# The rest of the first attention layer: three chunks joined inside attention's last blocks, the fourth in the layers' first two slots

## The edit

The phase of its own is gone. Its work is written once, as functions for one chunk at a time (`joining`), and called in two places. Chunks 0 to 2 are joined inside the last blocks of the first attention: each has seven pieces on TensorE, placed behind chosen steps once the last row maxima are done (`join_steps`), and VectorE and GpSimd do the rest after their own last work of that phase. VectorE now makes the copies that ScalarE made, and applies the second norm that ScalarE applied. Chunk 3 is joined inside the first two slots of the layers, with the memory of PSUM and SBUF that the later stages don't use yet. The outputs are kept in `o_early` and `o_last` in place of `o_all`. The last turn of maxima may be placed one block earlier. The weights of projection and the tables of the layers are loaded during block 9 of the attention, the scales and the output weights at the start of the layers, and the zeroing of four tiles moves to GpSimd's start of the layers. What is removed with the phase is the code printed above for it.

```diff
 
 
+
+            rden = sb(f"{name}_rden", [P, 4, HEADS1])
+            (raw_full, r_made, raw_free, back_full, back_free, a_full, a_normed, x1_made, y_rows, t_full, y_turned) = (
+                sem(f"{name}_{x}") for x in ("raw_full", "r_made", "raw_free", "back_full", "back_free", "a_full",
+                                             "a_normed", "x1_made", "y_rows", "t_full", "y_turned"))
+            stats1, power1, apply1, _, _ = group_norm(f"{name}_ln1", sb)
+            stats2, power2, apply2, _, _ = group_norm(f"{name}_ln2", sb)
+
+            def heads(t):
+                return raw[t % 2].rearrange("p (h r) -> p h r", r=32)
+
+            def turn_heads(pe, t):
+                n = t // 4 - first
+                if t % 4 >= 2:
+                    pe.wait_ge(raw_free, t - 4 * first - 1)
+                elif n >= 1:
+                    pe.wait_ge(a_normed, n)
+                for q in range(QUADS):
+                    last = pe.transpose(raw[t % 2][:, q * P:(q + 1) * P], heads_of(q, t), ident[:])
+                last.then_inc(raw_full, 1)
+
+            def turn_back(pe, t):
+                n = t // 4 - first
+                pe.wait_ge(raw_free, t - 4 * first + 1)
+                if t % 4 == 0 and n >= 1:
+                    pe.wait_ge(y_turned, n)
+                pe.transpose(back[:, t % 4 * P:(t % 4 + 1) * P], o_rows[t % 4], ident[:]).then_inc(back_full, 1)
+
+            def project_heads(pe, n):
+                pe.wait_ge(back_free, n - first + 1)
+                for k in range(4):
+                    last = pe.matmul(att[:, k * P:(k + 1) * P], o_t[:, k * P:(k + 1) * P], wproj_t[:], start=True, stop=True)
+                last.then_inc(a_full, 1)
+
+            def turn_rows(pe, n):
+                pe.wait_ge(y_rows, n - first + 1)
+                for k in range(4):
+                    last = pe.transpose(turned_rows[:, k * P:(k + 1) * P], rows_of(n)[k], ident[:])
+                last.then_inc(t_full, 1)
+
+            def divide_pair(v, t):
+                for u in (t, t + 1):
+                    v.wait_ge(raw_full, u - 4 * first + 1)
+                    v.reciprocal(rden[:, u % 4, :], heads(u)[:, :, DK]).then_inc(r_made, 1)
+                for u in (t, t + 1):
+                    v.wait_ge(r_made, u - 4 * first + 1)
+                    if u // 4 > first:
+                        v.wait_ge(back_full, u - 4 * first - 3)
+                    v.tensor_tensor(o_rows[u % 4].rearrange("p (h d) -> p h d", h=HEADS1), heads(u)[:, :, 0:DK],
+                                    rden[:, u % 4, :].unsqueeze(2).broadcast_to([P, HEADS1, DK]),
+                                    ALU.mult).then_inc(raw_free, 1)
+
+            def take_back(v, n):
+                v.wait_ge(back_full, 4 * (n - first + 1))
+                if n > first:
+                    v.wait_ge(a_full, n - first)
+                v.tensor_copy(o_t, back).then_inc(back_free, 1)
+
+            def first_norm(v, n):
+                v.wait_ge(a_full, n - first + 1)
+                stats1(v, n - first, tiles_of(att))
+
+            def add_normed(v, n):
+                apply1(v, n - first, rows_of(n), tiles_of(att)).then_inc(a_normed, 1)
+                v.wait_ge(a_normed, n - first + 1)
+                for k in range(4):
+                    last = v.tensor_tensor(xin[:, 4 * n + k, :], xin[:, 4 * n + k, :], rows_of(n)[k], ALU.add)
+                last.then_inc(x1_made, 1)
+                v.wait_ge(x1_made, n - first + 1)
+                stats2(v, n - first, xin_tiles(n))
+
+            def second_rows(v, n):
+                apply2(v, n - first, rows_of(n), xin_tiles(n)).then_inc(y_rows, 1)
+
+            def take_rows(v, n):
+                v.wait_ge(t_full, n - first + 1)
+                return v.tensor_copy(Y[:, 1 + n * BANK:1 + (n + 1) * BANK], turned_rows)
+
+            return (turn_heads, turn_back, project_heads, turn_rows, divide_pair, take_back, first_norm, add_normed,
+                    second_rows, take_rows, power1, power2, y_turned)
+
...
+        EARLY = T // BANK - 1
         o_stack = ExitStack()
-        o_all = right(o_stack)("o_all", [P, QUADS, T])
-        with ExitStack() as ctx:
+        o_last = right(o_stack)("o_last", [P, QUADS, BANK])
+
...
             sb = right(ctx)
...
+            (turn_heads, turn_back, project_heads, turn_rows, divide_pair, take_back, first_norm, add_normed,
+             second_rows, take_rows, join_power1, join_power2, y_turned) = joining(
+                "join", sb, sem1, 0, lambda q, t: o_early[:, q, t * P:(t + 1) * P], [sc_bank[0][:], sc_bank[1][:]],
+                sc_bank[2][:], sc_bank[0][:], sc_bank[2][:], [o_rows[:, k, :] for k in range(4)], o_t[:], yrow_tiles)
+            passing_sb = right(passing)
+            w_rows = passing_sb("w_rows", [P, 4, P])
...
-                                waiting = turn in made and turn <= b + 1 and max(now, begins) > made[turn] + 700
+                                waiting = turn in made and turn <= max(b + 1, BLOCKS - 1 if b == BLOCKS - 3 else 0) and max(now, begins) > made[turn] + 700
...
-                            if turn in made and turn <= b + 1 and turn < BLOCKS:
-                                if late or max(now, begins) > made[turn] + 700:
+                            if turn in made and turn <= max(b + 1, BLOCKS - 1 if b == BLOCKS - 3 else 0) and turn < BLOCKS:
+                                if late or max(now, begins) > max(made[turn] + 700, freed[-SC] + 200):
...
+
+
+            JOIN_FROM = 2 + max(steps_before(b) + j for places in (unit_places, turn_places) for (b, j, _), it in places.items()
+                                if not isinstance(it, range) or len(it))
+            join_steps = {}
+            for n in range(EARLY):
+                for k, after in enumerate((0, 1, 2, 3, 4, 5, 10)):
+                    join_steps.setdefault(JOIN_FROM + 11 * n + after, []).append((n, k))
+            assert max(join_steps) < steps_before(BLOCKS)
...
+
+                    def load_layers():
+
+                        sp.wait_ge(turn_full, NG + 1)
+                        sp.wait_ge(v_full, NG)
+                        sp.wait_ge(r2_made, NQK)
+                        for u in range(NQK):
+                            sp.wait_ge(parts_stored[u], 16 * (1 if u % 2 else PARTS))
+                        for p in range(3):
+                            cols = slice(p * INNER, (p + 1) * INNER)
+                            sp.dma_start(wqkv_sb[:, cols], wqkv[0, :, cols]).then_inc(layer_loaded[p], 16)
+                        sp.dma_start(rot[:], rot_tables.rearrange("(n p) (k d) -> p n k d", p=P, k=4)).then_inc(consts_loaded, 16)
+                        sp.dma_start(halo_col[:], halo_factor).then_inc(consts_loaded, 16)
+                        sp.dma_start(wmask_f[:], window_mask).then_inc(consts_loaded, 16)
...
                             load_keys(b // 2)
+                        if b == 8:
+                            load_layers()
...
+                    for n in range(EARLY):
+                        join_power1(g, n)
+                        join_power2(g, n)
...
+                    v.memset(Y[:, 0:1], 0.0)
+                    for n in range(EARLY):
+                        divide_pair(v, 4 * n)
+                        divide_pair(v, 4 * n + 2)
+                        take_back(v, n)
+                        first_norm(v, n)
+                        add_normed(v, n)
+                        second_rows(v, n)
+                        take_rows(v, n).then_inc(y_turned, 1)
...
                         mm.then_inc(pv_done, 1)
 
+                    def join(n, k):
+                        if k == 0:
+                            if n == 0:
+                                pe.wait_ge(sc_free, len(ALL_UNITS))
+                                pe.wait_ge(m_copied, BLOCKS)
+                            pe.wait_ge(o_free, QUADS * (n + 1))
+                            turn_heads(pe, 4 * n)
+                            turn_heads(pe, 4 * n + 1)
+                        elif k <= 4:
+                            turn_back(pe, 4 * n + k - 1)
+                            if k <= 2:
+                                turn_heads(pe, 4 * n + k + 1)
+                        elif k == 5:
+                            project_heads(pe, n)
+                        else:
+                            turn_rows(pe, n)
...
@@ -694,6 +851,8 @@
                                     values(b, j - 1)
                                 elif b >= 1:
                                     values(b - 1, steps_of(b - 1) - 1)
+                            for n, k in join_steps.get(steps_before(b) + j, ()):
...
-        with o_stack, ExitStack() as ctx:
...
+            LATE = NT // 4 - 1
+            (turn_heads, turn_back, project_heads, turn_rows, divide_pair, take_back, first_norm, add_normed,
+             second_rows, take_rows, late_power1, late_power2, _) = joining(
```

(86 more changed lines are left out.)

133 lines of the change are left out of this document (4 added, 129 removed).

## The computation

```python
def _L0_attn_ref(x, w_attn, w_proj):        # 16 heads of 8, causal
    qkv = jnp.einsum('btc,oc->bto', x, w_attn)
    q, k, v = jnp.split(qkv, 3, axis=-1)
...
    attn = jnp.einsum('bhqd,bhkd->bhqk', q, k) * DK ** (-0.5)
    attn = jnp.where(mask, -jnp.inf, attn)
    attn = jax.nn.softmax(attn, axis=-1)
    out = jnp.einsum('bhqk,bhkd->bhqd', attn, v)
    out = out.transpose(0, 2, 1, 3).reshape(b, t, c)
    out = jnp.einsum('btc,oc->bto', out, w_proj)
    return out
...
# x: (1, 2048, 128) float32
x = x + _layernorm(_L0_attn_ref(_layernorm(x), L0_attn_w_attn, L0_attn_w_proj))
# _L0_ffn_ref: six layers, 16 heads of 64, windows of 32
for i in range(DEPTH):
    x = attn_layer(shift_tokens(x), Wqkv[i], q_scale[i], k_scale[i], Wo[i]) + x
    x = ffn_layer(shift_tokens(x), ln_g[i], ln_b[i], W1[i], b1[i], W2[i], b2[i]) + x
x = x + _layernorm(_L0_ffn_ref(_layernorm(x), ...))
```

## Baseline

| | |
|---|---|
| median of 3 executions | 2226.26 us (2224.94 to 2229.13) |
| the profiled execution | 2224.98 us, span 2223.2 us |
| mean granted clock of TensorE | 0.979 |
| PE busy | 2117.8 us (95%) |
| DVE busy | 1931.0 us (87%) |
| ACT busy | 1774.5 us (80%) |
| POOL busy | 1151.1 us (52%) |

### One profiled run, no edit

One profiled execution on the slowest core, in us unless ns is written; L12 is line 12 of the kernel. 1 busy time (PEld: TensorE's weight loads), 2 busy tenths in 40 slices (PEclk: granted clock), 3 DMA queues, 4 the chain that ended last, 5 costly groups with the idle time before them and its releaser, 6 DMA issues. The chain is left out here.

```text
span 2223.2 us, 54208 instructions
## 1 busy us (share of the span) xinstructions
PE 2117.8 (95%) x21396; PEld 1306.9 (59%) x21396; DVE 1931.0 (87%) x2616; ACT 1774.5 (80%) x2166; POOL 1151.1 (52%) x507
## 2 busy tenths in 40 slices
PE   7999999994899999999999999999999999999996
PEld 3333333232576666676666666666666666666663
DVE  7899999205999999999999999999999999999984
ACT  2556656873689988999989989989999889898883
POOL 2100000002777766766766776677666667766650
PEclk8999999996899999999999999999999999999998
DMA  5011000011111111111111111111111111111111
GB/s 148 24 33 33 12 7 7 1 62 31 30 40 30 47 50 40 50 30 45 43 49 40 30 58 40 40 40 39 49 49 40 40 30 51 56 36 34 33 36 29
DMA packets 54965, 88.01 MB, mean 40 GB/s; under 512 B 16373, under 2 KB 37683, under 8 KB 54707
## 3 DMA queue, kind: packets, MB, share of 16 engines
q1 hardware_dynamic: 54707, 84.46, 13.6%
HBM read 29.51 MB, written 4.19 MB: 15 GB/s over the span
## 5 line engine op out<-in xcount | busy, mean ns | idle before, releaser
L1026 POOL TENSOR_TENSOR prod_s<-qk_n,tab 128x1024 f32<-128x1024 f32 x192 | 450.4, 2366 | 510.0 <-DVE qk_n L1169 510.0
L1450 PE MATMUL pj<-wqkv_sb,xs 128*128 128x512 f32 x1152 | 573.0, 620 | 16.6 <-ACT xs L1306 11.2
L1116 POOL TENSOR_TENSOR rnorm<-ssum,minus_half 128x32 f32<-128x32 f32 x96 | 521.2, 5429 | 20.0 <-DVE ssum L1163 19.9
L565 ACT ACTIVATE probs<-st 128x1024 f32<-128x1024 f32 (+3 forms) x320 | 273.5, 894 | 151.4 <-PE st L652 81.2
L494 DVE TENSOR_REDUCE mpart<-sc 128x1 f32<-128x512 f32 (+3 forms) x560 | 336.9, 666 | 32.4 <-PE sc L630 15.4
L1450 PEld LDWEIGHTS pj<-wqkv_sb,xs 128*128 128x128 f32 x1152 | 197.9, 191 | 182.0 <-issue 154.7
L1183 DVE TENSOR_TENSOR prod_c<-prod_c,prod_s 128x1024 f32<-128x1024 f32 x192 | 234.8, 1223 | 6.9 <-POOL prod_s L1026 3.7
L1176 DVE TENSOR_TENSOR prod_c<-qk_n,tab 128x1024 f32<-128x1024 f32 x192 | 234.5, 1221 | 3.3
L1157 DVE TENSOR_REDUCE ssum<-squares 128x16 f32<-128x1024 f32 x192 | 224.6, 1210 | 8.8 <-ACT squares L1317 8.8
L1459 PEld LDWEIGHTS tb<-ident,prod_c 128*128 128x128 f32 x1536 | 176.6, 141 | 86.9 <-issue 80.6
L1317 ACT ACTIVATE squares<-pj 128x1024 f32<-128x1024 f32 x192 | 196.6, 1024 | 30.5 <-PE pj L1450 28.2
(11 more groups left out here) (138 smaller groups left out, 3780.4 us busy)
## 6 DMA issues: line engine op xcount, KB each, us to landing
v_odd<-v_even SPq DMA_DIRECT2D x96, 384.0 KB, 3.5
v_odd<-v_even SPq DMA_DIRECT2D x96, 128.0 KB, 3.4
wqkv_sb<-in_L_ffn_Wqkv_dram SPq DMA_DIRECT2D x18, 512.0 KB, 3.9
q_rows<-q_parts SPq DMA_DIRECT2D x48, 96.0 KB
k_rows<-k_parts SPq DMA_DIRECT2D x9, 384.0 KB
wo_sb<-in_L_ffn_Wo_dram SPq DMA_DIRECT2D x6, 512.0 KB, 4.0
rot<-const_rot_dram SPq DMA_DIRECT2D x1, 2048.0 KB, 10.7
w_sb<-in_L_ffn_W_dram SPq DMA_DIRECT2D x6, 341.0 KB
```

Of the source, the lines that this page charges most:

```text
L565: a.activation(probs[n % 2][:, 2 * r:2 * r + 2, off:BANK], st_bank[r][:, :, off:BANK], ACT.Exp, scale=float(DK) ** -0.5).then_inc(exp_done ...
L1026: eng.tensor_tensor(dst[:, :, ::-1, :], src, table.broadcast_to([P, HEADS, 2, DIM_HEAD // 2]), ALU.mult).then_inc(sin_done[p], 1)
L1116: g.tensor_tensor(rnorm[:].rearrange("p k h -> p (k h)"), ssum[:].rearrange("p k h -> p (k h)"), minus_half[:, 0:2 * HEADS], ALU.pow).then ...
L1450: last = pe.matmul(pj[:, r * BANK:(r + 1) * BANK], xs[s][:], wqkv_sb[:, cols], start=True, stop=True)
```

## On the chip

The edit saved 1.2% of the run time.

The changed kernel takes 2198.51 us (median of 4 executions, 2197.67 to 2202.26), the kernel before 2225.6 us beside it. The ratio is 0.988, with a 95% interval of 0.986 to 0.990. The profiled execution took 2197.67 us with a span of 2195.8 us and a mean granted clock of 0.985.

A forecast was written before the change was run, and what follows sets the result against it. TensorE was taken to set the pace in attention's last blocks, and the phase after to lie wholly on the path. The sum was 2226.3 - 41.8 + 9.9 + 5.0 = 2199.4 us, predicted as 2199, range 2190 to 2210.

The forecast's parts named there:

- The phase removed, less one passage: Between attention and the layers: the 45.6 us phase goes, one passage of 3.79 us stays, giving back 41.8 us.
- TensorE's pieces in attention: Attention's last blocks: TensorE has almost no slack, so 28 turns and products cost 3.3 us a chunk, 9.9 us for three.
- The fourth chunk in the first slots: Layers' first two slots: the fourth chunk's join delays them, partly falling into waits; 5 us charged.
- the serial chain in the first slot: Layers' first slot: the fourth chunk's serial chain delays the second slot by an estimated 1.5 us more.
- VectorE's work ahead of the second slot's clamp: Layers' second slot: one application, addition and statistics round go between VectorE's almost unbroken pieces; such rounds repeated every 3.52 us.
- The clock: Granted clock, 0.58 in ten microseconds of the old phase, may stay higher without the long gap; nothing counted.
- The strongest way to end slower: Attention: inserted turns wait on VectorE and GpSimd, 21 steps each losing 1.5 us more, giving 2231 us; slower given 0.02.

## Looking back

### Why the prediction was right, and where its terms were off

The time fell because a phase of 45.6 us between attention and the layers, in which TensorE was mostly idle, shrank to one passage of 3.2 us, in which the engines wait for each other; 11.4 us of the 42.4 saved came back in attention's last three blocks and 3.6 us in the layers, which leaves the 27.4 us between the two profiled spans. The main mechanism was forecast: a phase that lay on the path goes, and TensorE's part of its work is paid back. That the 2199 us of the forecast met the measured 2198.5 within a microsecond is luck: the terms missed by up to two microseconds each, to both sides, and the misses cancelled.

- **The phase removed, less one passage: 41.8 us forecast, 42.4 measured.** The old phase lay wholly on the path, so its length was the gain. The passage that remains is 3.17 us and not 3.79. With only the fourth chunk given a phase again, ScalarE's pause between attention and the layers grew to 20.33 us and the kernel took 2215.8 us.

- **TensorE's pieces in attention: 9.9 us forecast, 9.6 measured.** With the three joins left out, and TensorE's program filled up with waits to its old length, attention's last three blocks took 103.55 us instead of 113.16. The idea held, since TensorE had almost no slack there, but two errors cancelled. Every one of the 28 instructions was priced at 0.12 us, as a turn; four products take 0.99 us, 0.25 each, and a turn back 0.16, so that a chunk is 3.9 us of TensorE and not 3.3. And a plain step of attention needs 1.95 us of TensorE but takes 2.07, since ScalarE and TensorE wait for each other; this slack hides an estimated 0.7 us of a chunk.

- **The turn of maxima moved one block ahead: not priced, 2.0 us measured.** This step of the prediction failed by omission: the diff's new condition makes TensorE ask for the last row maxima 1.49 us before VectorE has them. With the joins left out and the turn left where the change puts it, block 13 took 39.04 us against 37.08 before. With the turn one step later the wait was gone and the three blocks took 111.9 us instead of 113.2, so 1.2 of the 2.0 us are the wait; the other 0.8 are not assigned. With the 9.6 us of the joins this makes the 11.6 us by which the three blocks grew, instead of the 9.9 forecast (attention's end came 11.4 us later, as block 13 had begun 0.1 us sooner).

- **The fourth chunk in the first slots: 5 us forecast, 4.5 us measured there and 3.6 us by the end, by another route.** The forecast was 1.5 us for the serial chain in the first slot and 3.5 us for VectorE's work ahead of the second slot's clamp, its last step before the power. The slots are timed by GpSimd's power, one for each. The first slot lost nothing: its power started 11.47 us after the layers' first copy, before 11.98 us, because the second projection ran at full clock (1.96 us, before 2.49). With the fourth chunk's work left out the power was at 11.98 us again and that projection took 2.57 us, so it was the inserted turns that kept TensorE from standing. Ahead of the second slot's power VectorE's insertion took 6.84 us instead of 3.5 (524.48 to 531.32), since two of its four additions of 128x128 took 1.26 and 2.43 us beside GpSimd's products. In the kernel before VectorE had been ready 2.2 us ahead of GpSimd there (558.37, the power at 560.54), and that hid a part. Net, the second power came 4.5 us later. With the additions moved ahead of the products each took 0.28 us, but the products started 3.8 us later and the power stayed where it was (30.74 us after the first copy instead of 30.76). The Trainium skill, SBUF — State Buffer, section "SBUF: two separate sides", says that VectorE with two inputs in SBUF and a GpSimd instruction that reads SBUF hold a shared pair of ports one after the other, whole instructions long; the trace agrees, with 0.28 us for such an addition alone and 2.43 us beside a product of 2.39 us.

- **What the layers give back later was in no term, and the 3.6 us owe something to it.** The kernel before loses 0.35 us at each of five places in the layers, 16 slots apart, where VectorE starts 0.57 us after ScalarE's gate has ended instead of 0.22; the changed kernel doesn't. With the joins left out it doesn't either. That is 1.7 us in the change's favour which no term of the sum held; why VectorE was late is not shown. Behind the last power the changed kernel lost 1.4 us again. Against the same kernel with the fourth chunk's work left out (2191.6 us) this work costs 6.9 us, more than the 5 forecast.

- **The clock: nothing counted, about half a microsecond seen.** The layers' first projection still took 3.75 us for four matmuls, at half clock, as before: TensorE had stood for 4.7 us ahead of it. The next two took 1.96 and 1.88 us where they had taken 2.49 and 3.43, and the fourth was at half clock again (3.65). Later, while TensorE waited 9.9 us for the fourth chunk's rows, the clock was 0.75 and 0.57 again.

- **The strongest way to end slower, joins waiting on VectorE and GpSimd inside attention, did not happen.** It would have cost 1.5 us at each of 21 places. In the 21 pieces of TensorE the only such wait was 0.64 us, for the rows of chunk 0.

### What to carry to other kernels

A phase in which the busiest engine is idle is worth its whole length, less one passage, if its work fits into engines that stand still elsewhere; what comes back is the part on the engine that sets the pace, and it is best priced from starts to next starts, one form of instruction at a time. Look in the diff for what was moved to make room, here one turn of maxima that cost 2.0 us. An experiment that leaves instructions out also moves every loop behind them, and so does the change itself: compare the slots of the loop first, before the whole time is read as the price of the work.

### What the runs showed of the hardware

- **The place of a loop in TensorE's program can cost 12 us.** With the joins of three chunks left out, and so 89 instructions fewer ahead of the layers' loop, TensorE stopped for 1.45 to 1.99 us at each of the four returns to the loop's start, waiting for nothing that the profile shows, and its matmuls ran at about half clock behind the stop. That made four slots 2.6 to 3.9 us longer, 12.2 us in all, and the kernel took 2204.1 us; with 89 instructions that only wait put at the program's start the long slots were gone and it took 2192.0 us. The Trainium skill, Runtime: NRT & Kernel Launch, section "Instruction fetch mechanics", says that a taken branch to an instruction outside the fetched window must wait for a fetch; the runs agree in so far as the stops stand near the loop's start and depend on where it lies. That they were such fetches was not shown.

- **A stop of TensorE of 1.5 us can be followed by half clock, and need not be.** After TensorE's wait of 1.49 us for the last row maxima in block 13 the granted clock was 0.76 and then 0.56, ten microseconds in all, in one run, and 1.00 in the five others with the same wait. In the run where it fell block 13 took 42.03 us; at full clock, with the joins left out likewise, it took 39.04.
